# Masks by part of the array's rows, keys and values in one pair of matmuls, and cross attention's scores in halves by position

## The edit

The masks are laid down from part of the rows: over 64 in self attention, over 16 in cross attention, with matmuls next to each other on different row groups. The weights of keys and values are packed so that one matmul over rows 0 to 63 and one over rows 64 to 127 give both for one sequence each; ScalarE copies each half bank out by itself, four activations for two. The cross scores are no longer made in pairs of banks but in halves by position over all four banks, so both maxima wait for the second half. Values have three buffers for one, the context rows two for four, and the second pair of matmuls of keys and values takes the place where values were projected, two turns ahead.

```diff
-    USES = (("y", -2), ("q", 2), ("k", 2), ("v", 0), ("va", 0), ("vb", 0))
+    USES = (("y", -2), ("q", 2), ("kv0", 2), ("kv1", 2), ("va", 0), ("vb", 0))
...
-                    for j in range(4):
-                        pe.matmul(ps_s[:, j, :, :, :].rearrange("p a e k -> p (a e) k"), ident16[:, :],
-                                  causal16[:, :].unsqueeze(1).broadcast_to([P, 2 * DC, S]), start=True, stop=False)
+                    for j in (0, 2, 1, 3):
+                        part = slice(S * (j // 2), S * (j // 2) + S)
+                        pe.matmul(ps_s[:, j, :, :, :].rearrange("p a e k -> p (a e) k"), place64[part, :],
+                                  causal16[part, :].unsqueeze(1).broadcast_to([S, 2 * DC, S]), start=True, stop=False)
...
-                def project_k(turn):
+                def project_kv(turn):
+
                     pe.wait_ge(cross.ct_in[turn % cross.CR], 16 * ((turn + cross.CR - 1) // cross.CR))
-                    cross.wait_for_bank(pe, "k", turn)
-                    pe.matmul(cross.bank("k", turn), cross.wts[:, 1, :], cross.ct(turn), start=True, stop=True).then_inc(cross.k_done, 1)
-
-                def project_v(turn):
-                    cross.wait_for_bank(pe, "v", turn)
-                    pe.matmul(cross.bank("v", turn), cross.wts[:, 2, :], cross.ct(turn), start=True, stop=True).then_inc(cross.v_done, 1)
+                    for i, what in enumerate(("kv0", "kv1")):
+                        cross.wait_for_bank(pe, what, turn)
+                        part = slice(S * i, S * i + S)
+                        pe.matmul(cross.bank(what, turn), cross.w_kv[part, :], cross.ct(turn)[part, :], start=True, stop=True).then_inc(cross.kv_done, 1)
...
                 def cross_scores(turn, g):
                     if g == 0:
                         pe.wait_ge(cross.q_ready, turn)
-                        pe.wait_ge(cross.k_ready, turn)
+                        pe.wait_ge(cross.kv_ready, 2 * turn)
                         if turn > 1:
                             pe.wait_ge(cross.centred, 2 * (turn - 1))
                     if turn > 2:
-                        pe.wait_ge(cross.pT_ready, 2 * (turn - 3) + g + 1)
-                    for r in (2 * g, 2 * g + 1):
-                        pe.matmul(cross.ps_s[:, r, :, :], ident16[:, :], cross.band16[:, :].unsqueeze(1).broadcast_to([P, cross.SLOTS, cross.SPAN]),
+                        pe.wait_ge(cross.pT_ready, 2 * (turn - 2))
+                    for r in range(4 if g == 0 else 0):
+                        part = slice(32 * r, 32 * r + cross.W)
+                        pe.matmul(cross.ps_s[:, r, :, :], cross.place16[part, :], cross.band16[part, :].unsqueeze(1).broadcast_to([cross.W, cross.SLOTS, cross.SPAN]),
                                   start=True, stop=False)
-                    for n in range(cross.SLOTS):
+                    for n in range(cross.SLOTS // 2 * g, cross.SLOTS // 2 * (g + 1)):
                         for u in range(2):
-                            for r in (2 * g, 2 * g + 1):
+                            for r in range(4):
...
                     if cross.real(t + 1):
                         cross_scores(t + 1, 1)
-                    if cross.real(t + 2):
-                        project_k(t + 2)
                     if cross.real(t - 1):
                         cross_attend(t - 1, 0, 0)
-                    if cross.real(t):
-                        project_v(t)
+                    if cross.real(t + 2):
+                        project_kv(t + 2)
...
+                def keep_kv(turn, i):
+
+                    act.wait_ge(cross.kv_done, 2 * (turn - 1) + i + 1)
...
+                    bank = cross.bank(f"kv{i}", turn)
+                    at_k, at_v = slice(S * i, S * i + S), slice(S * (1 - i), S * (1 - i) + S)
+                    nc.scalar.activation(cross.kp[at_k, turn % 2, cross.LEFT:cross.LEFT + D], bank[at_k, :], ACT.Identity, bias=cross.bias[at_k, 1:2])
+                    nc.scalar.activation(cross.vp(turn)[at_v, cross.LEFT:cross.LEFT + D], bank[at_v, :], ACT.Identity, bias=cross.bias[at_v, 2:3]
+                                         ).then_inc(cross.kv_ready, 1)
...
                     if cross.real(t + 2):
-                        keep_k(t + 2)
-                    if cross.real(t):
-                        keep_v(t)
+                        keep_kv(t + 2, 0)
                     if cross.real(t - 1):
                         first_heads(t - 1, 0)
+                    if cross.real(t + 2):
+                        keep_kv(t + 2, 1)
...
                 def cross_softmax_a(turn, g):
                     n = 2 * (turn - 1) + g + 1
-                    dve.wait_ge(cross.scored, n)
+                    dve.wait_ge(cross.scored, 2 * turn)
```

More of the change, by code:

```diff
@@ L504, in __init__ @@
         self.band16 = s.sb("band16", [P, SPAN], BF16)
+        self.place16 = s.sb("place16", [P, P], BF16)
+        self.at_place = s.sb("at_place", [P, W])
         self.head_mask = s.sb("head_mask", [P, QH])
         self.q_bias = s.sb("q_bias", [P, QH])
-        self.wts = s.sb("wts", [P, 4, P])
+        self.w_q = s.sb("w_q", [P, P])
+        self.w_kv = s.sb("w_kv", [P, P])
+        self.w_o = s.sb("w_o", [P, P])
         self.bias = s.sb("bias", [P, 4])
-        self.more_ct = s.sb("more_ct", [P, 2, D])
-        self.cts = (first_rows.xg[:, 0, :], first_rows.xg[:, 1, :], self.more_ct[:, 0, :], self.more_ct[:, 1, :])
+        self.cts = (first_rows.xg[:, 0, :], first_rows.xg[:, 1, :])
         self.kp = s.sb("kp", [P, 2, D + W])
@@ L517, in __init__ @@
         self.q = at_wide[:, 0:n].rearrange("p (t n h a) -> p t n h a", t=2, n=NBLK, h=QH)
-        self.vp = at_wide[:, n:n + D + W]
+        self.more_vp = s.sb("more_vp", [P, self.VR - 1, D + W])
+        self.vps = [at_wide[:, n:n + D + W]] + [self.more_vp[:, i, :] for i in range(self.VR - 1)]
         n = 2 * 2 * 4 * P
@@ L529, in __init__ @@
         self.consts = s.sem("cross_consts")
+        self.folded = s.sem("folded")
         self.tables = s.sem("cross_tables")
@@ L533, in __init__ @@
         self.q_done = s.sem("q_done")
-        self.k_done = s.sem("k_done")
-        self.v_done = s.sem("v_done")
+        self.kv_done = s.sem("kv_done")
         self.q_ready = s.sem("q_ready")
-        self.k_ready = s.sem("k_ready")
-        self.v_ready = s.sem("cross_v_ready")
+        self.kv_ready = s.sem("kv_ready")
         self.v_turned = s.sem("v_turned")
@@ L560, in __init__ @@
                 self.order += [("block", blocks.banks_until(self.turned_piece(t)) + j) for j in range(blocks.banks(self.turned_piece(t)))]
-        self.emptied = {"q": (self.q_ready, 1, 0), "k": (self.k_ready, 1, 0), "v": (self.v_ready, 1, 0),
+        self.emptied = {"q": (self.q_ready, 1, 0), "kv0": (self.kv_ready, 2, -1), "kv1": (self.kv_ready, 2, 0),
                         "va": (self.vT_ready, 2, -1), "vb": (self.vT_ready, 2, 0), "y": (norm.y_ready, 1, NT),
@@ L572, in ct, with vp @@
         return self.cts[turn % self.CR]
+    def vp(self, turn):
+        return self.vps[turn % self.VR]
     def pT(self, turn):
@@ L615, in attentions0 @@
         half_mask = s.sb("half_mask", [P, 2])
-        ident16 = s.sb("ident16", [P, P], BF16)
+        place64 = s.sb("place64", [P, P], BF16)
         causal16 = s.sb("causal16", [P, S], BF16)
@@ L761, in _ @@
                 for dst, src in ((cross.band[:, :], k["band"]), (cross.head_mask[:, :], k["head_mask"]),
-                                 (cross.wts[:, :, :], w["wts"]), (cross.bias[:, :], w["bias"])):
+                                 (cross.bias[:, :], w["bias"]), (cross.w_q[:, :], w["wts"][:, 0, :]), (cross.w_o[:, :], w["wts"][:, 3, :]),
+                                 (cross.w_kv[0:S, 0:S], w["wts"][0:S, 1, 0:S]), (cross.w_kv[0:S, S:P], w["wts"][0:S, 2, 0:S]),
+                                 (cross.w_kv[S:P, 0:S], w["wts"][S:P, 2, S:P]), (cross.w_kv[S:P, S:P], w["wts"][S:P, 1, S:P])):
                     sp.dma_start(dst, src).then_inc(cross.consts, 16)
@@ L776, in _ @@
                     if turn > cross.CR:
-                        sp.wait_ge(cross.v_done, turn - cross.CR)
+                        sp.wait_ge(cross.kv_done, 2 * (turn - cross.CR))
                     sp.dma_start(cross.ct(turn), rows(ctx, turn - 1)).then_inc(cross.ct_in[turn % cross.CR], 16)
@@ L787, in _ @@
                     sp.wait_ge(norm.stored[n], 16 * (NT // 2 + 1))
-                sp.wait_ge(cross.v_done, NT)
+                sp.wait_ge(cross.kv_done, 2 * NT)
                 for n in range(2):
@@ L886, in project_q @@
                     cross.wait_for_bank(pe, "q", turn)
-                    pe.matmul(cross.bank("q", turn), cross.wts[:, 0, :], xt[:, (NT + turn) % XR, :], start=True, stop=True).then_inc(cross.q_done, 1)
-                def project_k(turn):
+                    pe.matmul(cross.bank("q", turn), cross.w_q[:, :], xt[:, (NT + turn) % XR, :], start=True, stop=True).then_inc(cross.q_done, 1)
+                def project_kv(turn):
```

(42 more changed lines are left out.)

4 lines of the change are left out of this document (2 added, 2 removed).

## The program it belongs to

```python
x = _layernorm(x + _L0_attn_ref(x, Wq, Wk, Wv, Wo))           # 32 heads of 16, 8 kv heads, causal over 64 positions
x = _layernorm(x + _L0_xattn_ref(x, ctx, Wq, bq, Wk, bk, Wv, bv, Wo, bo))

def _L0_xattn_ref(x, cond, ...):     # 8 heads of 8, 64 channels, 512 positions, window 16
    q = _pointwise(Wq, bq, x)
    k = _pointwise(Wk, bk, cond)     # padded by 8 and 7
    v = _pointwise(Wv, bv, cond)
    dots = jnp.einsum('bhdt,bhdtw->bhtw', qh, k_win) * scale
    attn = jax.nn.softmax(dots, axis=-1)
    out = jnp.einsum('bhtw,bhdtw->bhdt', attn, v_win).reshape(B, C, T)
    return _pointwise(Wo, bo, out)
```

## The kernel as it stood

| | |
|---|---|
| median of 3 runs | 1309.68 us (1305.0 to 1312.12) |
| profiled execution, its own time | 1318.67 us |
| its span (the slowest of 8 cores) | 1316.7 us; the others 1292.6 to 1313.2 |
| mean granted clock of the cores | 0.859 to 0.893 |
| TensorE busy | 1086.2 us, 82% of the span |
| VectorE busy | 987.0 us, 75% |
| ScalarE busy | 658.4 us, 50% |
| GpSimd busy | 385.2 us, 29% |
| self attention's masks, L840 | 38.2 to 281.3 us |
| cross attention's scores, L922 | 304.7 to 596.4 us |

### Its profile

One profiled execution on the slowest core, in us unless ns is written; L12 is line 12 of the kernel. 1 busy time (PEld: TensorE's weight loads), 2 busy tenths in 40 slices (PEclk: granted clock), 3 DMA queues, 4 the chain that ended last, 5 costly groups with the idle time before them and its releaser, 6 DMA issues. The chain is left out here.

```text
span 1316.7 us, 34332 instructions; the slowest of 8 cores (1292.6 to 1316.7 us)
## 1 busy us (share of the span) xinstructions
PE 1086.2 (82%) x14970; PEld 685.1 (52%) x14970; DVE 987.0 (75%) x1462; ACT 658.4 (50%) x962; POOL 385.2 (29%) x301
## 2 busy tenths in 40 slices
PE   2799999978999999988399999996636998956477
PEld 1466666645666666665244444443333765624464
DVE  2788888875688777776667549998983598879764
ACT  2355555564565555554122239997952455423121
POOL 0355555551333232433100012222650011114410
PEclk9798888998989787888599999997857999977689
DMA  6111111131121111100201012243427557412100
GB/s 148 30 51 45 42 49 49 37 80 57 47 71 60 62 46 58 52 20 19 81 25 41 1 48 101 96 138 123 160 72 206 152 171 232 153 42 52 53 10 17
DMA packets 55425, 98.50 MB, mean 75 GB/s; under 512 B 14476, under 2 KB 17644, under 8 KB 53900
## 3 DMA queue, kind: packets, MB, share of 16 engines
q1 hardware_dynamic: 55276, 96.31, 23.7%
HBM read 75.58 MB, written 20.71 MB: 73 GB/s over the span
## 5 line engine op out<-in xcount | busy, mean ns | idle before, releaser
L1803 PE MATMUL f0g_ps_w<-f0x_xqT,f0u_wgu 128*128 128x512 f16 (+1 forms) x1056 | 232.6, 381 | 5.3 <-ACT f0g_up L1865 4.0
L1803 PEld LDWEIGHTS f0g_ps_w<-f0x_xqT,f0u_wgu 128*128 128x128 f16 (+1 forms) x1056 | 105.6, 101 | 127.6 <-ACT f0g_up L1865 5.9
L1424 POOL TENSOR_TENSOR a_pr<-a_pr,a_cross_rs 128x1024 f32<-128x1024 f32 x32 | 60.5, 1912 | 156.6 <-DVE a_cross_rs L1297 156.6
L2082 POOL TENSOR_SCALAR f_inner<-f0g_gate_count,f0g_gate_par 128x512 f32<-128x512 uint16 (+1 forms) x44 | 33.9, 771 | 213.5 <-ACT f0g_gate_count L1855 213.5
L1136 ACT ACTIVATE a_pr<-a_sc 128x1024 f32<-128x1024 f32 x32 | 33.9, 1059 | 111.0 <-DVE a_sc L1287 110.9
L922 PEld LDWEIGHTS a_ps_s<-a_kp,a_full 32*64 32x64 f32 x4096 | 74.7, 150 | 27.7 <-issue 27.7
L922 PE MATMUL a_ps_s<-a_kp,a_full 32*64 32x32 f32 x4096 | 79.7, 233 | 10.9 <-issue 10.8
L811 PE MATMUL a_ps_qkv<-a_w_all,f0w_wd 128*128 128x512 f16 (+1 forms) x384 | 75.1, 359 | 14.7 <-DVE f0w_wd L57 14.7
L1283 DVE TENSOR_REDUCE a_cross_mx<-a_ps_s 128x32 f32<-128x1024 f32 x32 | 39.1, 1222 | 53.1 <-PE a_ps_s L922 53.1
L1844 ACT ACTIVATE f_inner<-f0g_ps_w 128x512 f32<-128x512 f32 (+1 forms) x44 | 26.3, 598 | 90.5 <-PE f0g_ps_w L1803 90.5
L811 PEld LDWEIGHTS a_ps_qkv<-a_w_all,f0w_wd 128*128 128x128 f16 x384 | 40.4, 106 | 46.7 <-issue 20.0
(11 more groups left out here) (337 smaller groups left out, 2726.8 us busy)
## 6 DMA issues: line engine op xcount, KB each, us to landing
up_scratch<-f0g_up SPq DMA_DIRECT2D x40, 256.0 KB, 2.5
f0x_xqT<-up_scratch SPq DMA_DIRECT2D x10, 1024.0 KB, 4.8
x_after<-a_xn SPq DMA_DIRECT2D x32, 256.0 KB, 2.2
h_stage<-in_latent_q SPq DMA_DIRECT2D x8, 1024.0 KB, 7.8
h_stage<-in_latent_o SPq DMA_DIRECT2D x8, 1024.0 KB, 8.7
a_xt<-in_x SPq DMA_DIRECT2D x16, 256.0 KB, 3.3
a_xt<-x_after SPq DMA_DIRECT2D x16, 256.0 KB, 2.8
f0u_xg<-x_after SPq DMA_DIRECT2D x16, 256.0 KB, 2.6
```

Of the source, the lines that this page charges most:

```text
L1424: nc.gpsimd.tensor_tensor(part, part, cross.per_row(cross.rs, g).unsqueeze(2).broadcast_to([P, 2 * cross.SLOTS, cross.SPAN]), ALU.mult).th ...
L1803: mm = pe.matmul(ps_w[0:r, bank, :], wgu[:, a, m, c, it * P:it * P + r], xqT[:, g, b, c, :], start=(c, a, b) == products[0], stop=(c, a, b ...
```

## A guess before measuring

It took cross attention as a loop between nearly full TensorE and VectorE, and TensorE as self attention's pace. From 1309.7 us: +15 cross attention, -8 self attention, +1 setup and extra clearing, about 1318 us, range 1292 to 1338.

## Measured

The edit cost 6.0% of the run time.

The changed kernel takes 1396.44 us (median of 4 runs, 1391.75 to 1459.64) where the kernel before took 1307.34 us beside it. The ratio is 1.0595, with a 95% interval of 1.0453 to 1.0736: slower by about 6%, some 78 us, where 1318 us was forecast, with a range to 1338. Part of the changed kernel's runs, the profiled one (1391.75 us) among them, had one die at a lower clock than the other, and the ratio leaves those out; in the stages discussed here that difference is small, with cross attention at 341.0 us on cores 0 to 3 and 342.9 us on the mean of all eight.

A forecast was written before the change was run, and what follows sets the result against it.

The forecast's parts named there:

- 1 us a turn, +15 us: Cross attention: later VectorE start weighed against removed TensorE work, at both clocks, as 1 us more a turn over 15 turns.
- cross attention is a loop of engines: Cross attention: TensorE and VectorE both nearly full, so removing TensorE work pays only if VectorE does not start later.
- leaned to slower: Whole kernel: chance 0.47 of slower by over 0.5%, against 0.33 faster by over 0.5% and 0.20 within 0.5%.
- from the first maximum to the end of the own heads: VectorE in a cross attention turn: 11.3 us from the maximum to the last own head, mostly unchanged by the change.
- The turn of 17.4 us: Cross attention on VectorE at full clock: one turn from row maximum to its fellow, expected to become about 19 us.
- the first term: Cross attention: VectorE's first maximum needs all scores, where before half; 4.6 us of TensorE time instead of 2.7, 1.9 us later.
- the sign of the clock: Cross attention at the lower clock: a score group takes 3.64 us, TensorE alone sets the turn, and removed work comes back.
- its other side of the bet: Cross attention: with 4 us less work a turn TensorE keeps the full clock, turns stay at their old mean; 1300 us total.
- self attention's 8 us: Self attention: TensorE sets the pace; four masks fall from 1.23 to about 0.6 us, some 0.55 us over 15 turns.
- the removed work: TensorE in a cross attention turn: about half the scores, three quarters of the masks and one of two projections, some 4 us.
- The half group of scores: TensorE in cross attention: half the scores at 1.0 us, if four row groups work at once where two did.

The follow-up runs named there:

- two later kernels: The changed kernel with both score halves together (ratio 1.0392), and the changed kernel with two matmuls added in TensorE's idle stretch (1.0411), each against the kernel before.

## Afterwards

### Why the prediction had the side right and the size wrong

**The main cause.** The changed kernel took 1.0595 times as long because cross attention's scores are made in halves by position: both of VectorE's row maxima then wait for the last score, and TensorE waits for what stands behind the first maximum. The prediction priced this at 1 us a turn, +15 us; cross attention took 342.9 us instead of 284.8, 3.9 us a turn. With the scores in halves alone, on top of the masks, the ratio to the kernel before went from 1.0066 to 1.0415, that is 3.5% or some 46 us, and cross attention took 340.6 us where the masks alone had 290.5. With the scores put back in pairs and everything else of the change kept, it took 300.8 us, at a ratio of 1.0171. The packed projections of keys and values cost a further 1.0% (1.0171 against 1.0066), with a gap 10 us longer ahead of cross attention, for which the prediction had no term, and the masks 0.7%. The product of the three is 1.0524, within the interval of the measured 1.0595 (1.0453 to 1.0736).

That the order of the scores carries the loss is shown by these runs. That it does so through the late maxima is read from the trace: no run made the maxima wait with the scores left in pairs. The rival in the same edit is that TensorE stops more often between small matmuls on four row groups. Between 320 and 560 us these stops grew from 5.3 to 11.2 us a core to 12.9 to 15.5, while its waits for VectorE's residual and ScalarE's copy of the queries, ahead of the keys and values, grew from 0.8 to 4.8 us a core to 28.4 to 35.0. So the stops have a part, the smaller one.

**Right: cross attention is a loop of engines, and VectorE would start later.** The prediction said that removing work from TensorE pays only where VectorE does not start later, and leaned to slower with a chance of 0.47. TensorE's work did shrink: by an estimate from busy share, step and clock it was 0.91 x 19.0 x 0.90, about 15.5 us a turn at the full clock before, and 0.77 x 22.9 x 0.73, about 12.9 us after. A step (the stage's length over 15) still grew from 19.0 to 22.9 us. Also right, nearly to the number: from the first maximum to the end of the own heads it said 11.3 us; a turn of the changed kernel has 11.5 us (424.48 + 1.52 - 414.46). The turn of 17.4 us that it started from was a short one: from first maximum to first maximum the mean was 18.4 us before, and 22.5 us after.

**Wrong, the first term: the delay of the first maximum.** The prediction counted 1.9 us more until the last score is done, from durations at the full clock, and 4.6 us in all from the masks on. In one turn of the changed kernel (core 6) it was 8.1 us (430.96 to 439.08): the output and query projections took 3.7 us together instead of 2.2, the scores 3.3 instead of 2.0, and TensorE stopped for 1.1 us between small matmuls. Its durations were measured correctly but at the full clock; across these projections the granted clock was 0.56 to 0.59.

**Wrong, the step left out: what waits behind the late maximum.** The prediction had no term for TensorE's own waits. Its next projection writes the bank that VectorE's residual empties, behind the first maximum: 2.5 us of idling in that turn's trace. The second of the packed pair writes the bank of the queries, which ScalarE copied out only after the first exponential: another 1.0 us. That this order carries part of the loss was shown by changing it alone: with ScalarE copying the queries ahead of the exponential, the changed kernel went from a ratio of 1.0595 to 1.0348, and cross attention from 342.9 to 319.2 us. TensorE idled 0.23 x 22.9 = 5.3 us a turn, where before it was 0.09 x 19.0 = 1.7 us.

**Wrong, the sign of the clock.** The prediction held that stretches at the lower clock would favour the change, and its other side of the bet even said that TensorE, with 4 us less to do, would keep the full clock. The mean granted clock in cross attention fell from 0.90 to 0.73. In the turn of the changed kernel whose delay was 8.1 us, it is at 0.50 for about 8 us behind the idle stretch of 2.5 us. The Trainium skill says in "TensorE: Matmul & The Clock Gate", on the clock gate, that the half rate is the default and activity is what releases it; by that rule less work was no reason to expect the full clock, and this trace agrees. With two matmuls added in the idle stretch the clock read 0.80 and cross attention took 7.7 us less, on another chip and in one execution of each, so the clock probably has a share of its own. An estimate from the means above adds up to the 3.9 us of a step: 3.6 us more idle time, 2.9 us more for the lower clock (17.6 us busy for 12.9 us of work, where it was 17.3 for 15.5), and 2.6 us less work. It does not say what would go if one of them went. How the loss divides by cause is open, and so is what sets the clock: the masks with packed projections had 0.77 with TensorE busy 0.89 of the time, so the idle share alone does not give it.

**Wrong: self attention's 8 us.** The prediction called TensorE the pace there, from a core whose granted clock was 0.83, and took 0.55 us a turn as won (its own figures, 1.23 and about 0.6, give 0.63). On the two cores of the same execution that had the full clock, TensorE was busy 0.88 of the time and the stage took 232.5 us; with the masks alone it is 228.9 us. The masks did fall from 1.04 to 0.60 us for four at the full clock, so the concurrency of row groups was right, but the stage gave back at most 3.6 us, and with the masks alone the whole kernel was slower by 0.7%. At the lower clock it was no better: the four masks fell from 1.23 to 0.70 us, and the stage from 243.6 us to between 239.8 and 240.8 on the four cores that read 0.82 in two later kernels, though TensorE had been busy 0.96 of the time there. So only about half of the masks' saving reached the stage at either clock; why is not shown. The 11 us by which the profiled executions differ in this stage are for the most part the clock of six cores in that one execution of before.

**Half right: the removed work.** The half group of scores was forecast at 1.0 us and takes 1.5 to 1.9 us. Four row groups work at once, but the fastest 128 matmul instructions of the changed kernel took 1.48 us, 11.6 ns each, where two row groups gave 2.07 us. The packed pair saves nothing unless both matmuls run side by side: separated by a wait each takes what a full projection takes, 1.12 us at the full clock; only with the queries copied first, and the wait between them gone, did both fit in 2.08 us at the half clock, and in 13 turns on the eight cores together in 1.1 us.

### What to carry to other kernels

In a loop between engines, ask first what the change does to the time at which the next engine may start, and follow everything that stands behind that start in each in-order stream, down to the bank that frees the first engine's next step; the work removed is second. Price the new loop with its holes in it: in the turn traced here TensorE's clock read 0.50 behind the idle stretch, and the steps behind it took up to twice as long. A clock read on one core of one execution is a property of that execution until other cores show the same.

### What the runs showed of the hardware that was not expected

- Small matmuls stop with no semaphore behind it that the profile shows. With 256 score matmul instructions in a row on four row groups, groups of 128 ran in 1.49 us and were followed by stops of up to 2.4 us, 33.8 us in all between 320 and 560 us on one core; where the halves stood apart it was 15.5 us, and with two row groups 7.4 us. In the turn read here a group was 128 matmuls and their 128 weight loads long, and the page counts 118 packets and 1.93 MB on the instruction queue, 16.4 KB each. That is 64 bytes for each of 256 instructions, if a packet holds one such group (an estimate). That TensorE outran the supply of its instructions is an inference from these numbers; no run tried it.
- A matmul on part of the rows takes no less by itself. The fp32 projection over 64 rows took 1.12 us for its two instructions, like the one over 128; the saving comes only from a neighbour on other row groups. The Trainium skill says the same of a matmul over 32 rows in "TensorE: Matmul & The Clock Gate", in the table under why this matters for your kernels; the traces agree for 64 rows.
- In self attention before, the granted clock read 0.81 in twelve windows of 4 us in a row, between its two levels, on a core with TensorE busy in 0.96 of that stretch, and 1.00 on two others of the same chip that did the same work. The Trainium skill, in the same page on the clock gate, states a limit of 13/16 for a die whose cores run dense matmuls, which has this number; but it says that the whole die is held, and here cores 6 and 7 were free of it while 4 and 5, of their die, were not. In two later kernels it was a single pair of cores that read 0.82 over 100 to 260 us (4 and 5 in one, 0 and 1 in the other), with the other six at 0.99.
